# A recurrent layer with joint 64x64-tile key and query states, and the squares of the queries halved twice on GpSimd

**Profiler page.** How to read it: one execution, slowest core, us unless ns; L and a number is a source line. 1 busy time by engine, 2 the same in 40 slices (tenths; PEclk the granted TensorE clock), 3 DMA queues, 4 the chain that set the end, 5 groups by cost and what they waited for, 6 DMA issues and landing times.

```text
span 1620.1 us, 27059 instructions
## 1 busy us (share of the span) xinstructions
PE 1472.7 (91%) x10349; PEld 1008.9 (62%) x10381; DVE 1158.1 (71%) x3056; ACT 696.0 (43%) x1279; POOL 476.9 (29%) x748
## 2 busy tenths in 40 slices
PE   3499989999898998999999998999989899899998
PEld 2266666666666666666666666666666666666665
DVE  3767876769667796667866787677876679666785
ACT  3234543345433553336543454434543355432652
POOL 2221442125330352304432045211433025230342
PEclk9699999999999999999999999999999999999999
DMA  6000000000000000000000000000000000000000
GB/s 195 7 1 1 2 8 7 1 1 2 7 7 1 1 2 7 7 1 1 2 14 1 1 1 8 7 1 1 1 8 7 1 1 2 7 7 1 1 1 7
DMA packets 20543, 13.80 MB, mean 9 GB/s; under 512 B 7328, under 2 KB 19264, under 8 KB 20416
## 3 DMA queue, kind: packets, MB, share of 16 engines
q1 hardware_dynamic: 17136, 7.30, 1.7%
q10 hardware_dynamic: 2768, 3.32, 0.7%
q0 software_dynamic: 512, 1.46, 0.3%
HBM read 9.97 MB, written 2.10 MB: 7 GB/s over the span
## 4 chain that ended last, share of the span: by engine, by line
PE 79%; DVE 11%; ACT 3%; issue 2%; POOL 0%; DVEq 0%; POOLq 0%
PE PS L734 10%; PE PS L581 9%; PE PS L813 7%; PE PS L583 6%; PE PS L582 6%; PE PS L808 6%; PE PS L864 4%; PE PS L543 3%; PE PS L843 2%; PE PS L725 2%; PE PS L647 2%; PE PS L853 2%; PE PS L624 2%; PE PS L792 2%; DVE region L1251 2%; PE PS L588 2%
## 5 line engine op out<-in xcount | busy, mean ns | idle before, releaser
L734 PE MATMUL PS<-wdT,region 128*128 128x128 f32 x1152 | 163.7, 286 | 22.5 <-DVE region L1385 13.5
L734 PEld LDWEIGHTS PS<-wdT,region 128*128 128x128 f32 x1152 | 138.7, 191 | 59.1 <-DVE region L1393 20.6
L1007 ACT ACTIVATE region<-PS 128x512 f32<-128x512 f32 x144 | 86.1, 598 | 150.5 <-PE PS L583 150.3
L813 PEld LDWEIGHTS PS<-Wst,region 128*64 128x64 f32 x1792 | 95.5, 136 | 84.9 <-issue 42.5
L1393 DVE TENSOR_TENSOR region<-region,PS 128x512 f32<-128x512 f32 x128 | 87.9, 687 | 63.2 <-PE PS L725 63.2
L1552 POOL TENSOR_TENSOR region<-region,s 128x512 f32<-128x512 f32 x64 | 66.9, 1045 | 197.3 <-DVE s L1460 197.3
L813 PE MATMUL PS<-Wst,region 128*64 128x128 f32 x1792 | 122.6, 279 | 0.0
L1043 ACT ACTIVATE region<-PS 128x512 f32<-128x512 f32 x128 | 76.4, 597 | 99.8 <-PE PS L813 99.6
L1385 DVE TENSOR_TENSOR region<-region,PS 128x512 f32<-128x512 f32 x144 | 97.9, 680 | 28.4 <-ACT region L1007 27.1
L1422 DVE TENSOR_REDUCE var<-region 128x8 f32<-128x512 f32 x128 | 86.9, 679 | 41.8 <-ACT region L1043 41.8
L808 PE MATMUL PS<-Est,sum 128*128 128x512 f32 x224 | 115.1, 596 | 0.0
(11 more groups left out here) (317 smaller groups left out, 3655.0 us busy)
## 6 DMA issues: line engine op xcount, KB each, us to landing
x<-L_attn_a_x SPq DMA_DIRECT2D x16, 128.0 KB, 2.7
out<-region SPq DMA_DIRECT2D x16, 128.0 KB, 2.4
region<-L_attn_b_wq ACTq DMA_DIRECT2D x1, 512.0 KB, 4.8
region<-L_ffn_Wg SPq DMA_DIRECT2D x1, 512.0 KB, 5.8
region<-L_ffn_Wu SPq DMA_DIRECT2D x1, 512.0 KB, 15.0
region<-L_attn_b_wk ACTq DMA_DIRECT2D x1, 512.0 KB, 7.7
region<-L_ffn_Wd SPq DMA_DIRECT2D x1, 512.0 KB, 20.5
region<-L_attn_b_wv ACTq DMA_DIRECT2D x1, 512.0 KB, 10.2
```

The source lines that it names most:

```text
L734: last = pe.matmul(PS[:, 0, c * P:(c + 1) * P], hid[k][:, c * P:(c + 1) * P], wdT[:, order[k], :], start=(k == 0 and c == 0), stop=(k == B ...
L813: last = pe.matmul(o[b * CHUNK:(b + 1) * CHUNK, h * P:(h + 1) * P], xT[:, hp, a:a + CHUNK], Wst[:, b, hp, :], start=False, stop=True, skip ...
L1007: act.activation(sg[k % 3], PS[:, 2 + k % 2, :], ACT.Silu).then_inc(S["sg_ready"], 1)
```

**Timings so far.**

| what | value |
|---|---|
| median of 3 runs | 1622.88 us |
| the profiled execution | 1622.18 us, span 1620.1 us |
| PE, busy | 1472.7 us (91%) |
| DVE, busy | 1158.1 us (71%) |
| ACT, busy | 696.0 us (43%) |
| POOL, busy | 476.9 us (29%) |
| mean granted clock of TensorE | 0.975 |
| L813 matmuls of the states | 1792, 122.6 us busy |
| L808 matmuls of the bias | 224, 115.1 us busy |
| L1037 copies of the states | 128, 75.8 us busy |
| L1422 sums of the squares | 128, 86.9 us busy |
| starts of the state update L843, pair 6 | 1146.98, 1154.92, 1162.64, 1170.58, 1178.30, 1185.49 us |

**Reference program.**

```python
def step(carry, inp):                      # one chunk of K = 64 tokens
    W, bb = carry
    xq_c, xk_c, xv_c = inp
    ...
    Z1 = xk_c @ W + bb                     # states of the keys
    mu = Z1.mean(-1, keepdims=True)
    std = jnp.sqrt(Z1.var(-1, keepdims=True) + EPS)
    x_hat = (Z1 - mu) / std
    ...
    dW = jnp.einsum('bhkc,bhkd->bhcd', eta * xk_c, grad_x)
    db = (eta * grad_x).sum(-2, keepdims=True)
    Wn, bn = (W - dW, bb - db)
    Zq = xq_c @ Wn + bn                    # states of the queries
    mu2 = Zq.mean(-1, keepdims=True)
    std2 = jnp.sqrt(Zq.var(-1, keepdims=True) + EPS)
    out = xq_c + g * ((Zq - mu2) / std2) + be
    return ((Wn, bn), out)
```

**Patch.** Wst holds the 64x64 states without the zeros, and ScalarE copies them in one instruction instead of two. State products run on 64x64 tiles of TensorE. In steps 1 and 3 to 6 the states of the keys for step n+1 and those of the queries of step n-1 are computed together: one bias part of four tiles, then the heads in two parts, in which keys and queries use different tiles; PE waits between the parts. The queries' results have the two sequences swapped in the partitions, and the output product swaps them back, with twice as many matmuls of half the weights. For queries 0 to 5 GpSimd adds the squares in two halvings (512 to 256 to 128 columns), after gc and before it adds to x and Est, and VectorE sums the last 128 columns at the end of its step. The queries' normalisation comes earlier in VectorE's step, and transposes and outputs come one step earlier.

```diff
+    sq2_half, sq2_quarter = rg("C", N // 4), rg("C", N // 8)
...
-    Wst = sb("Wst", [P, 2, HP, P])
+    Wst = sb("Wst", [P, 2, HP, AD])
...
 # TensorE
+                def bias(o, n, swap):
+
+                    for b in range(2):
+                        last = pe.matmul(o[rows(b ^ swap), :], sum64[rows(b), rows(b)], Est[rows(b), half(n)],
+                                         start=True, stop=False, skip_group_check=True)
+                    return last
+
+                def heads_of(a, o, xT, n, h, swap, start=False):
+
+                    for b in range(2):
+                        t, hp = n // 2 * P + b * CHUNK, n % 2 * 4 + h
+                        last = pe.matmul(o[rows(b ^ swap), (2 * h + a) * AD:(2 * h + a + 1) * AD], xT[rows(a), hp, t:t + CHUNK],
+                                         Wst[rows(a), b, hp, :], start=start, stop=True, skip_group_check=True)
+                    return last
+
+                def both_bias(n, m):
+
+                    pe.wait_ge(S["e_sum"], at("e_sum", n - 1))
+                    if m:
+                        pe.wait_ge(S["xh2_ready"], at("xh2_ready", m))
+                    bias(PS[:, n % 2, :], n, 0)
+                    tiles_signal(bias(PS[:, query_bank(m), :], m, 1))
+
+                def both_heads(n, m, a):
+
+                    if not a:
...
+                        pe.wait_ge(S["w_copied"], at("w_copied", n - 1))
+                    tiles_order()
+                    for h in range(4):
+                        z_last = heads_of(a, PS[:, n % 2, :], xkT, n, h, 0)
+                        if (a, h) == (1, 3):
+                            z_last.then_inc(S["z_ps"], 1)
+                        q_last = heads_of(1 - a, PS[:, query_bank(m), :], xqT, m, h, 1)
+                    if a:
+                        q_last.then_inc(S["q2_ps"], 1)
+                    else:
+                        tiles_signal(q_last)
...
-                        last = pe.matmul(o[:, 0:CH], outT[:, h, :], wo[:, h, :], start=(h == k and not first and n != LAST),
-                                         stop=(h == k + 3 and n != LAST - 1))
+                        for b in range(2):
+                            last = pe.matmul(o[rows(b), 0:CH], outT[:, h, rows(1 - b)], wo[:, h, :],
+                                             start=(h == k and not first and n != LAST), stop=True, skip_group_check=True)
...
 # TensorE, steps n = 3 to 6
-                        transposed(n - 3)
-                        keys(n)
-                        keys_states(n + 1)
-                        output(n - 3, slot("y", n - 3)).then_inc(S["ring_full"], 1)
-                        query_states(n - 1)
+                        o = slot("xk", n)
+                        key_transpose(n, o, 0)
+                        key_transpose(n, o, 1)
+                        both_bias(n + 1, n - 1)
+                        key_transpose(n, o, 2)
+                        both_heads(n + 1, n - 1, 0)
+                        key_transpose(n, o, 3).then_inc(S["ring_full"], 1)
+                        both_heads(n + 1, n - 1, 1)
+                        transposed(n - 2)
                         target(n + 1)
+                        output(n - 2, slot("y", n - 2)).then_inc(S["ring_full"], 1)
...
 # VectorE
                     link(dve.tensor_tensor(bank(0, n), bank(0, n), bc(rs, n), ALU.mult))
+                    if n >= 2:
+                        normalise_queries(n - 2, query_rstd(n - 2))
                     scaled = mark(dve.tensor_tensor(gxh, xh, gg_rep[:, hf], ALU.mult))
-                    if n >= 2:
-                        variance(sq2, var2, "sq2_done", "var2_ready", n - 2)
...
-                    if n >= 2:
-                        normalise_queries(n - 2, query_rstd(n - 2))
                     need(product)
...
                     dve.tensor_tensor(eg[:, hf], xh, gc, ALU.subtract).then_inc(S["eg_ready"], 1)
+                    if 0 < n < LAST:
+                        dve.wait_ge(S["sq2_folded"], at("sq2_folded", n))
+                        dve.reduce_sum(col(var2, n - 1), sq2_quarter.rearrange("p (h d) -> p h d", d=AD // 4), AX.X).then_inc(S["var2_ready"], 1)
...
 # GpSimd
                     pool.tensor_tensor(heads(gc), heads(gc), bc(ra, n), ALU.mult).then_inc(S["gc_ready"], 1)
+                    if 0 < n < LAST:
+                        whole, fold = heads(sq2), sq2_half.rearrange("p (h d) -> p h d", d=AD // 2)
+                        pool.wait_ge(S["sq2_done"], at("sq2_done", n))
+                        link(pool.tensor_tensor(fold, whole[:, :, 0:AD // 2], whole[:, :, AD // 2:AD], ALU.add))
+                        pool.tensor_tensor(sq2_quarter.rearrange("p (h d) -> p h d", d=AD // 4), fold[:, :, 0:AD // 4],
+                                           fold[:, :, AD // 4:AD // 2], ALU.add).then_inc(S["sq2_folded"], 1)
```

More of the change, by code:

```diff
@@ L73, in shape_constants @@
         "c_sum64": (rows[:, None] // CHUNK == rows[None, :] // CHUNK).astype(np.float32),
+        "c_swap64": (rows[:, None] // CHUNK != rows[None, :] // CHUNK).astype(np.float32),
         "c_band": np.concatenate(s, 1).astype(b16),
@@ L107, in hybrid_block @@
     wq, wk, wt = (sb(n, [P, 2, AH * AD], fp32r) for n in ("wq", "wk", "wt"))
-    sum64 = sb("sum64", [P, P])
+    sum64, swap64 = sb("sum64", [P, P]), sb("swap64", [P, P])
     wo = sb("wo", [P, HP, CH])
@@ L215, in hybrid_block @@
     rowsb = [rg("S", N // 2).bitcast(bf16) for _ in range(3)]
-    small = [(identb, t["c_identb"]), (sum8, t["c_sum8"]), (sum64, t["c_sum64"]),
+    small = [(identb, t["c_identb"]), (sum8, t["c_sum8"]), (sum64, t["c_sum64"]), (swap64, t["c_swap64"]),
              (band, t["c_band"]), (bandT, t["c_bandT"]), (onehot, t["c_onehot"]), (shiftmask, t["c_shift"]),
@@ L408, in hybrid_block @@
     ring_order = [("lr", 0)] + [("xkT", h) for h in range(4)] + [("xqT", 0), ("xk", 0)] + [("xqT", h) for h in range(1, 4)]
[L409 to L423, removed]
+    ring_order += [("xkT", h) for h in range(4, HP)] + [("xk", 1), ("xk", 2)] + [("xqT", h) for h in range(4, HP)]
+    ring_order += [("outT", 0), ("y", 0)]
+    for n in range(3, STEPS):
+        ring_order += [("xk", n), ("outT", n - 2), ("y", n - 2)]
+    ring_order += [("outT", LAST - 1), ("outT", LAST)]
     def passed(what, n):
@@ L477, in hybrid_block @@
         ring_full ring_free w_init lr_arg lr_exp z_ps sq_done var_ready std_ready s1_ready gc_ready
-        eg_ready w_ps w_copied target_ps grad_ready e_sum rs_ready eta_ready s2_sum s2_ready y_last q2_ps sq2_done var2_ready std2_ready xh2_ready res
+        eg_ready w_ps w_copied target_ps grad_ready e_sum rs_ready eta_ready s2_sum s2_ready y_last tiles_done sq2_folded q2_ps sq2_done var2_ready std2_ready xh2_ready res
         dve_step pool_step presets presets_step""".split()
@@ L503, in hybrid_block @@
         "ring_full": len(ring_order), "ring_free": len(ring_order), "w_init": 1, "lr_arg": 1, "lr_exp": 1, "z_ps": 8, "sq_done": 8,
-        "var_ready": 8, "std_ready": 8, "s1_ready": 8, "gc_ready": 8, "eg_ready": 8, "w_ps": 8, "w_copied": 16, "target_ps": 8, "grad_ready": 8,
+        "var_ready": 8, "std_ready": 8, "s1_ready": 8, "gc_ready": 8, "eg_ready": 8, "w_ps": 8, "sq2_folded": 6, "w_copied": 8, "tiles_done": 14, "target_ps": 8, "grad_ready": 8,
         "e_sum": 8, "rs_ready": 8, "eta_ready": 1, "s2_sum": 8, "s2_ready": 8, "y_last": 1,
@@ L783, in queriesT, with key_transpose @@
                         by_parts(slot("xqT", h), wq[:, :, h * P:(h + 1) * P], xnT2).then_inc(S["ring_full"], 1)
+                def key_transpose(n, o, h):
+                    a = n // 2 * P
+                    return pe.transpose(o[:, h * P:(h + 1) * P], xkT[:, n % 2 * 4 + h, a:a + P], ident)
                 def keys(n):
@@ L789, in keys @@
                         pe.wait_ge(S["ring_free"], at("ring_free", passed("xkT", (3, HP - 1)[n])))
-                    a = n // 2 * P
                     for h in range(4):
-                        last = pe.transpose(o[:, h * P:(h + 1) * P], xkT[:, n % 2 * 4 + h, a:a + P], ident)
+                        last = key_transpose(n, o, h)
                     last.then_inc(S["ring_full"], 1)
@@ L802, in target, with rows, tiles_signal, tiles_order @@
                     by_parts(o, xnT2[:, :, a:a + P], wt[:, :, half(n)], start=False).then_inc(S["target_ps"], 1)
-                def states(bank, xT, n, full, updates):
-                    o = PS[:, bank, :]
+                def rows(b):
+                    return slice(b * CHUNK, (b + 1) * CHUNK)
+                tiles_done = [at("tiles_done", 0)]
+                def tiles_signal(last):
+                    tiles_done[0] += 1
+                    return last.then_inc(S["tiles_done"], 1)
+                def tiles_order():
+                    pe.wait_ge(S["tiles_done"], tiles_done[0])
@@ new lines, in both_bias @@
+                def both_bias(n, m):
[6 more added lines that the diff above has]
+                    if not a:
+                        if m < 2:
```

(89 more changed lines are left out.)

2 lines of the change are left out of this document (removed).

**Forecast.** It took TensorE and VectorE as both full in steps 3 to 6, VectorE remaining the limit: +1.4 us a pair there, near +1 with steps 1, 2 and 7, times 8: +8 us, 1631 us, range 1607 to 1650.

**After the run.** New time over old: 1.0534, so slower.

| | before | after |
|---|---|---|
| median, us | 1622.7 | 1708.92 |
| runs | 1621.25 to 1623.59 (4) | 1708.11 to 1711.06 (4) |
| ratio | 1 | 1.0534, 95% interval 1.0516 to 1.0553 |
| span of the profiled execution, us | 1620.1 | 1707.7 |
| mean granted clock of TensorE | 0.975 | 0.945 |

A forecast was written before the change was run, and what follows sets the result against it.

The forecast's parts named there:

- TensorE needs 6.7 us a step: Steps 3 to 6: with the states computed jointly, TensorE would need about 6.7 us of a step averaging 7.85 us.
- VectorE idles 0.4 to 0.6 us after its last product: Steps 3 to 6: VectorE's sum waits for GpSimd's halvings, estimated 1.2 us, starting only when gc is finished.
- VectorE's step is 8.2 us: Steps 3 to 6: 7.85 - 0.6 + 0.25 + 0.5 idle + 0.2 = 8.2 us, 0.35 us more than before.
- 0.25 for new dependences: Steps 3 to 6: allowance of 0.25 us for new dependences within VectorE's step.
- Step 1 gives back 1.5 us: Step 1 of the recurrent layer, taken as bound by TensorE: gives back about 1.5 us.
- Step 2 loses about 1.5 us: Step 2 of the recurrent layer: takes on a transpose and an output, about 1.5 us.
- Keys and queries together only save time: Joint states: bias paid once, 1.66 us saved, estimated half a microsecond of it lost to waits and doubled output matmuls.
- Step 7 loses some TensorE work: Step 7 of the recurrent layer: loses some TensorE work; no size given.
- The clock: TensorE's granted clock: cited as 1.00 in a window of steps 3 to 6, with no change forecast.
- The strongest way to the other side: Halvings hide behind L1473, VectorE's step falls to 7.5 us, 3 us a pair saved: 1599 us; faster by over 0.2%: 0.30.

**Why the prediction was wrong.**

The prediction said 1631 us (1607 to 1650), slower by 8 us; the kernel takes 1708.92 us, slower by 86. The direction was right, and so was one wait in the steady step; most of the size was missed. Of about 86 us, the layer's end has 32, step 2 has 27, steps 3 to 6 have 25 and step 7 has 10; step 1 gives 8 back.

The main cause is twofold. In the steady steps the change takes work off TensorE but makes the loop over VectorE and GpSimd longer and ties TensorE to it. TensorE then idles (6.77 us busy in a step of 8.60, against full before), and its granted clock falls to the lower level in the layer, at its end above all. Step 2 is another case: there TensorE stays the limit (busy for 12.21 us of 12.80, at full clock), and it got more work. Removing GpSimd's halvings alone, with one sum moved to a later step, gave 1680.1 us, 28.8 less. Filling TensorE's idle time with matmuls whose results are unused, and nothing else, gave 1684.2 us, 24.7 less. The two overlap, since without the halvings the mean clock rises from 0.945 to 0.963 by itself.

- *TensorE needs 6.7 us a step.* Right: 6.77 us busy. Two states together take 2.28 us against the 2.1 us forecast.
- *VectorE idles 0.4 to 0.6 us after its last product, since the halvings of about 1.2 us start only after gc.* Right: it waits 0.46 us, the halvings take 0.73 and 0.46 us. With whole sums on VectorE, placed where it waits for gc anyway, the step was 8.09 us instead of 8.60.
- *VectorE's step is 8.2 us.* Too short: 8.60. "0.25 for new dependences" was mis-sized. Before, the normalisation of a query (0.69 us and its reciprocal) ran in the shadow of GpSimd's first product for gc. It now stands ahead of the sum that this product waits for. The rows of both kernels show it moved, but even without the halvings the step stayed 0.25 us above the 7.83 us of before; that rest was not taken apart.
- *Step 1 gives back 1.5 us.* It gave 1.0.
- *Step 2 loses about 1.5 us.* It loses 3.4 (12.81 against 9.44 us). TensorE's queue was the limit. The transpose and output of query 0 cost it 2.7 us: with the outputs one step later and nothing else changed, step 2 took 10.12 us. Of the other 0.7 us, 0.6 is two states computed apart on 64x64 tiles, 2.28 us each where they took 1.98. VectorE's wait of 4.87 us for the halvings of query 1 was hidden there: with that sum moved to step 3 alone, step 2 stayed at 12.80 us. It was next in line, though: with the outputs later alone, step 3 grew by 4.8 us.
- *Keys and queries together only save time.* This was never questioned: the joint start had no wait in the sum beyond half a microsecond for the parts and the output. A joint start waits for the later of two conditions. The keys' states, which carry the recurrence, came to wait for the squares, sum, root and normalisation of the previous query, because they start with the new query's states in one bank. From the end of query 1's states to the next keys' bias it was 1.5 us before (1146.97 to 1148.46 us), and 3.1 us with the halvings gone and the outputs put back (384.0 to 387.1 us). Computing the states apart in step 3 alone, with the root taken after the copy, brought that kernel from 1671.1 to 1661.0 us; the two edits were not tried one by one. In the changed kernel itself the chain of waits of a steady step does not pass through TensorE, so what the joint start costs there is not shown.
- *Step 7 loses some TensorE work*, and the end of the layer was not in the sum. Step 7 grew from 7.20 to 8.42 us and the end from 10.57 to 14.57 us. In the layer's end the granted clock was 0.62 in a window of 8.70 us, after TensorE had idled for 2.02 us ahead of the last update. With unused matmuls added where TensorE waits, the end was 12.13 us; the other 1.6 us over the time before stays open.
- *The clock* had no term at all. The mean fell from 0.975 to 0.945. With two levels of 1 and one half, that is 2 x 0.055 x 1707.7 = 188 us at the lower one, against 81 us before. The Trainium skill, in "TensorE: Matmul & The Clock Gate", section "Terms", puts the penalty at the time spent below full clock times the missing share; by that the extra 107 us cost an estimated 54 us. The trace agrees only as a bound: the unused matmuls gave back 24.7 us net, with their own cost in it and the mean clock at 0.969.

The strongest way to the other side, halvings hidden behind the last product, did not happen: they end 0.43 us after it.

The Trainium skill warns in "TensorEngine Tiling (Array Packing)", section "PSUM Bottleneck", that tiles speed up TensorE and not the engines that empty PSUM. The trace agrees in part: after the tiles it was not ScalarE's copies (3.31 us busy of 8.60) but VectorE and GpSimd that set the step.

What stays open: with the halvings gone, the outputs as before and step 3 apart, the kernel is still 37.6 us slower than before the change, 4.7 us a pair: 1.6 in steps 2 and 3, 1.4 each in step 7 and the end, 1.4 in steps 4 to 6, less the gain in step 1. Little of it can be the clock: from mean clocks of 0.972 and 0.975, TensorE was at the lower level for an estimated 93 us against 81, and 12 us at half clock cost 6 us at most. How much is the joint start in steps 4 to 6 was not settled.

**What to carry to other kernels.**

Where two engines are both nearly full, price the other engine's loop in full, edge by edge, before taking work off the first; a saving there turns into idle time, and here the clock came down with it. Where the first engine is the only limit, as in step 2 here, each piece of work moved into that step costs its full length. Two products that are started together wait for the later of their conditions: check that the one which carries the recurrence doesn't inherit a wait from the one that doesn't. A part of a sum handed to a helper engine pays only if that engine is free when the data is there: 0.69 us of VectorE's time in the shadow of a wait cost less than 0.46 us of waiting and a 0.29 us sum at the end of its step.

**What the runs showed of the hardware that was not expected.**

- More TensorE work made a kernel faster: matmuls with unused results, and the waits that order them, were the only addition, and 24.7 us were gained. The same addition to the kernel without halvings and with the outputs later cost 16.7 us; there the joint bias (8.65 us a step instead of 8.09 to 8.38) and the last update (10.05 us instead of 8.63) had to wait for it.
- An idle stretch of TensorE of about 2 us was followed by the lower clock (2.18 us of idle time, then 32 records in 1.03 us instead of 0.69), and with the unused matmuls in those places the mean clock rose from 0.945 to 0.969.
- Four 64x64 tiles did run side by side: 32 records of 64 columns on all four took 0.69 us and 16 records on two of them 0.68 us, where 16 records of 128 columns on 128x64 took 1.09 us before, and a joint bias of 8 records of 512 columns 1.09 us, about as long as 2 records on 128x128 (1.12 us). So two states started together took as long as one computed apart, 2.28 us, and the one apart got slower than before the change (1.98 us).
